# Bias and weights of a graph layer fetched on the queue of the blocks, behind the fifth and sixth block

### What does this kernel compute?

```python
h = maximum(layernorm(x), 0)
A_hat = adj + eye(8192)
d = A_hat.sum(axis=1) ** -0.5
out = x + (d[:, None] * A_hat * d[None, :]) @ h @ W.T + b
```

### What was edited?

SyncE issues W ahead of the load with number 5 (behind the first strip's fifth block) and the bias ahead of number 6 (behind the sixth), in place of W right after the first x and of the bias on GpSimd's queue. x loads are not counted in these numbers.

```diff
+WEIGHTS_AT, BIAS_AT = 5, 6
...
                     sp.dma_start(x_sb[:, i % 2].rearrange("p a d -> p (a d)"), x_v[i]).then_inc(x_loaded[i], 16)
-                    if i == 0:
-                        sp.dma_start(wT_sb[:], wT).then_inc(weights_loaded, 16)
                     continue
                 n = n - sum(load[0] == "x" for load in plan.sequence[:n])
+                if n == WEIGHTS_AT:
+                    sp.dma_start(wT_sb[:], wT).then_inc(weights_loaded, 16)
+                if n == BIAS_AT:
+                    sp.dma_start(bias_sb[:], b[0:1, :].to_broadcast([P, D])).then_inc(bias_loaded, 16)
...
             nc.gpsimd.affine_select(out=ident_sb[:], in_=ident_sb[:], compare_op=ALU.not_equal, fill=1.0, base=0,
                                     pattern=[[-1, P]], channel_multiplier=1).then_inc(ident_ready, 1)
-            pool.dma_start(bias_sb[:], b[0:1, :].to_broadcast([P, D])).then_inc(bias_loaded, 16)
```

### What does the profiler show before the change?

How to read it: one execution, slowest core, us unless ns; L and a number is a source line. 1 busy time by engine, 2 the same in 40 slices (tenths; PEclk the granted TensorE clock), 3 DMA queues, 4 the chain that set the end, 5 groups by cost and what they waited for, 6 DMA issues and landing times.

```text
span 964.7 us, 15721 instructions
## 1 busy us (share of the span) xinstructions
PE 880.6 (91%) x6308; PEld 818.6 (85%) x6308; DVE 535.1 (55%) x559; ACT 556.5 (58%) x982; POOL 118.1 (12%) x173
## 2 busy tenths in 40 slices
PE   0277899899899999999999999999999999999997
PEld 0166899799899999999999998989988888888885
DVE  5262251051141434165333146999988888888885
ACT  2834423325424254628866557854488787787785
POOL 4010200010000101012222103312100000000000
PEclk9999999999999999999999999999999999999999
DMA  9999999999999999999999999899999999999910
GB/s 342 418 421 420 422 418 403 414 416 405 423 416 417 415 415 419 421 420 419 419 422 417 416 420 416 348 414 363 339 423 418 397 387 390 391 385 388 388 69 33
DMA packets 53799, 373.39 MB, mean 387 GB/s; under 512 B 6096, under 2 KB 6224, under 8 KB 9312
## 3 DMA queue, kind: packets, MB, share of 16 engines
q1 hardware_dynamic: 52416, 368.14, 93.8%
q0 software_dynamic: 1312, 4.26, 1.3%
HBM read 368.18 MB, written 4.19 MB: 386 GB/s over the span
## 4 chain that ended last, share of the span: by engine, by line
PE 68%; DMA 27%; ACT 3%; SPq 1%; issue 1%; DVE 0%; POOL 0%; ACTq 0%
PE main_ps L900 33%; DMA block_sb<-adj 14%; PE main_ps L929 11%; PE main_ps L937 11%; PE main_ps L931 10%; DMA guest_sb<-rows_adj 7%; DMA block_sb<-rows_adj 4%; DMA guest_sb<-adj 2%; ACT block_sb L1008 1%; ACT guest_sb L1008 1%; PE turn_ps L946 1%; PE z_ps L878 1%; PE main_ps L910 1%; SPq L732 1%; SPq L729 1%
## 5 line engine op out<-in xcount | busy, mean ns | idle before, releaser
L900 PE MATMUL main_ps<-z_sb,block_sb 128*128 128x129 f32 (+1 forms) x3712 | 432.7, 277 | 21.0 <-DMA block_sb<-adj 20.0
L900 PEld LDWEIGHTS main_ps<-z_sb,block_sb 128*128 128x128 f32 x3712 | 424.8, 193 | 25.5 <-DMA block_sb<-adj 25.1
L1008 ACT ACTIVATE block_sb<-block_sb 128x2048 f32<-128x2048 f32 (+3 forms) x101 | 146.2, 1449 | 186.3 <-DMA block_sb<-rows_adj 186.3
L806 DVE TENSOR_TENSOR low_sb<-block_sb,high_sb 128x1024 fp32r<-128x1024 f32 x174 | 206.0, 1228 | 24.8 <-ACT high_sb L1040 24.3
L778 DVE TENSOR_TENSOR total_sb<-total_sb,main_ps 128x516 f32<-128x516 f32 (+1 forms) x98 | 67.5, 689 | 242.2 <-PE main_ps L900 242.1
L1040 ACT ACTIVATE high_sb<-block_sb 128x1024 fp32r<-128x1024 f32 x174 | 173.9, 1050 | 47.2 <-issue 37.6
L929 PE MATMUL main_ps<-high_sb,zhi_sb 128*128 128x512 f32 x456 | 180.1, 395 | 0.0
L931 PE MATMUL main_ps<-high_sb,zlo_sb 128*128 128x512 f32 x456 | 178.0, 390 | 0.0
L937 PE MATMUL main_ps<-low_sb,zhi_sb 128*128 128x512 f32 x456 | 122.5, 390 | 0.0
L900 PE MATMUL main_ps<-z_sb,guest_sb 128*128 128x129 f32 (+1 forms) x832 | 100.7, 281 | 17.4 <-issue 11.0
L900 PEld LDWEIGHTS main_ps<-z_sb,guest_sb 128*128 128x128 f32 x832 | 98.1, 197 | 18.2 <-issue 11.3
(11 more groups left out here) (55 smaller groups left out, 452.6 us busy)
## 6 DMA issues: line engine op xcount, KB each, us to landing
block_sb<-adj SPq DMA_DIRECT2D x203, 1024.0 KB, 9.1
block_sb<-rows_adj SPq DMA_DIRECT2D x74, 1024.0 KB, 10.4
guest_sb<-adj SPq DMA_DIRECT2D x53, 1024.0 KB, 7.9
guest_sb<-rows_adj SPq DMA_DIRECT2D x17, 1024.0 KB, 9.2
x_sb<-x SPq DMA_DIRECT2D x16, 256.0 KB, 9.6
out<-y_sb POOLq DMA_DIRECT2D x16, 256.0 KB, 4.4
wT_sb<-wT SPq DMA_DIRECT2D x1, 64.0 KB, 2.4
bias_sb<-b POOLq DMA_DIRECT2D x1, 64.0 KB, 7.0
```

The source lines that it names most:

```text
L806: nc.vector.tensor_tensor(low_sb[slot_of[n]][:, 2 * h:2 * h + 2], slot_ap(slot_of[n])[:, 2 * h:2 * h + 2], high_sb[(2 * k + h) % HALVES][: ...
L900: mm = nc.tensor.matmul(stat_tile(pair, c, width), tile[:, a, c * P:(c + 1) * P], z_sb[:, j, a, 0:width], start=first and a == 0 and c % 2 ...
L1008: nc.scalar.activation(piece, piece, ACT.Copy, accum_out=pieces_sb[:, s % 2, a, which:which + 1]).then_inc(pieces_done, 1)
```

### What were the times without the change?

| what | before |
|---|---|
| median of 3 runs | 966.53 us (964.02 to 967.06) |
| profiled execution, own time | 966.45 us |
| its span | 964.7 us |
| TensorE matmul busy | 880.6 us (91%) |
| VectorE / ScalarE / GpSimd busy | 535.1 / 556.5 / 118.1 us |
| DMA moved | 373.39 MB, mean 387 GB/s |
| chain that ended last | PE 68%, DMA 27%, ACT 3% |
| bias load, issue to landing | 7.0 us |
| W load, issue to landing | 2.4 us |

### What happened to the run time?

Run time stayed within half a per cent, down by 0.22%.

| | before | after |
|---|---|---|
| median of 22 runs each | 966.31 us (964.02 to 969.30) | 963.76 us (963.30 to 965.94) |
| ratio, 95% interval | | 0.9978 (0.9970 to 0.9986) |
| profiled execution, own time / span | 966.45 / 964.7 us | 963.42 / 961.5 us |
| TensorE matmul busy | 880.6 us | 879.2 us |

By the ratio the kernel became 2.1 us faster (1.4 to 2.9 us).

What follows compares the result with a forecast made beforehand. The prediction took the blocks' DMA queue as the bound. Its terms, 0.4 us for the issue plus 1.3 us from a cleaner start less 0.5 us for small packets, gave 1.2 us: 966.5 to 965.3 us, range 962.8 to 967.8 us.

Steps and rivals of the forecast that it cites:

- a shift of the stream is a shift of the end: Blocks' DMA queue, whole kernel: whatever shifts the stream of blocks early should shift the end by about as much.
- 0.4 us for W's issue: SyncE's queue at the start: taking W's issue (0.42 us) out from ahead of the first block gains 0.4 us.
- 1.3 us from a cleaner start: First 8 us: of some 3 us lost, 1.3 us comes back without the bias packets; x, W's rows and first latency remain.
- 0.5 us for both small loads among the blocks: Busy block queue: the 128 KB moved later cost 0.5 us (0.3 us by bytes, perhaps 1 us by packets).
- the later arrival costs nothing: W and bias land near 18 to 22 us; TensorE starts at 30.24 us, GpSimd's next work came at 31.56 us.
- The way to a slower end: Small loads each hold the busy queue 1.7 us, nothing won at start: 969.9 us; slower by over 0.3% given 0.10.

### Why the prediction had the time, and not its parts

The time, 963.76 us, lies in the range given (962.8 to 967.8 us, likeliest 965.3), and the outcome held likeliest, a change within 0.3%, came: the change is 0.22%. The sum of the terms had a gain of 1.2 us; the ratio shows 2.1 us (1.4 to 2.9). That it came so near is in part luck: the gain at the start and the cost of the moved loads were both put too low, and the two errors partly cancelled.

The main cause: the two small loads, W and the bias, no longer run ahead of the first block or in its first microseconds. The stream of 1 MB blocks starts at its full rate (434 GB/s from 4 to 6 us, 250 before). The sixteen completions that report the landing of its first block lie 0.43 us apart, where they were 4.24 us apart, and ScalarE starts on the first strip's last row piece 2.47 us earlier (33.55 for 36.02 us). From 450 to 600 us the stream is as full as before (418 GB/s in both), and the lead is still there at the end: the last store is issued 3.20 us earlier.

- **That a shift of the stream is a shift of the end** held. In the seven kernels tried, the last row piece of the first strip came 0.85 to 3.76 us earlier, and the medians fell by 0.8 to 3.5 us, each within 0.5 us of its shift: 1.87 and 2.0 us with only W moved, 0.85 and 0.8 with only the bias moved, 2.47 and 2.55 with both.
- **0.4 us for W's issue** held as such: SyncE issued the first block at 1.18 in place of 1.66 us. But it was taken for all that W's move could bring.
- **1.3 us from a cleaner start, credited to the bias, with W's 512-byte rows among what would remain** is the step that failed. The fifth block, which is ahead of both loads in their new places, landed 4.39 us earlier (at 15.99 in place of 20.38 us), where the terms for the issue and the start made 1.7 us. W's rows move out as well, and at the start they were worth as much as the bias: the fifth block landed at 18.36 us with only W moved and at 18.35 us with only the bias moved, 2.0 us earlier in each. At the end W's move alone brought 2.0 us and the bias's alone 0.8 us (not clear of zero), for the bias costs more in its new place. With W ahead of the first block, VectorE got that block at 10.53 us beside the bias load of the kernel before, and at 8.46 to 8.55 us where no load read one row again and again there, whether one or two small loads preceded it on the queue; with W behind at least one block, at 6.06 to 6.36 us. One block ahead of W was nearly enough: so issued the kernel took 963.86 us.
- **0.5 us for both small loads among the blocks** was mis-sized, and unevenly so. The lead of 4.39 us at the fifth block was 2.47 us at the last row piece, so both together cost 1.9 us. The mean of W's sixteen completions came 0.18 us after that of the block ahead of it, the bias's 1.51 us. When the bias tile was filled from 128 different rows of W in place of one row read 128 times, its 64 KB took 0.19 us, the stretch of 118 GB/s at 18 to 20 us was gone, and the kernel took 962.49 us. So the bias load's repeated row still costs some 1.3 us (1.0 us if each kernel is compared with the kernel before in its own session).
- **That the later arrival costs nothing** held: W landed at 16.2 us, a little ahead of the 18 to 22 us given, and the bias at 20.4 us. GpSimd waited 1.61 us for the bias and had no other work until 29.11 us; TensorE started at 26.29 us and first used W at 38.0 us.
- **The way to a slower end, 1.7 us for each small load in the busy queue and nothing won at the start**, came true by most of its size for the bias (1.51 us) and hardly for W (0.18 us), and the start gained more than both cost.

What no row of the profile's page shows is how the lost time was held: the sixteen completions of a load were out of step. Of the 2.47 us by which the last row piece came earlier, 1.49 us (1.85 less 0.36) is its last completion drawing closer to the mean of its sixteen, and only 0.98 us is the mean itself. In the kernel before, the eleven loads behind the first block on its queue, to the last row piece, all kept a spread of 2.77 to 2.80 us, and each was done only with its last completion. The Trainium skill (DMA: Bandwidth & Descriptors, section "Why a DMA increments its semaphore by 16 and not by 1") says that a DMA runs on up to 16 engines that finish independently, and that only the full count means that all data has landed. The trace agrees: 16 completions for each load, those of the first block 4.24 us apart before and 0.43 us after.

The Trainium skill (DMA: Bandwidth & Descriptors, section "Specifications") gives 512 bytes as the smallest transfer that reaches line rate. This case comes near that for different rows (W's 64 KB in 0.18 us is 364 GB/s, beside the stream's 418 to 434) and not for one row read again and again (64 KB in 1.51 us is 43 GB/s); there the measurement decides.

What stays open: why a small load ahead of the first block puts that block's completions out of step. W's own completions lie 0.5 us apart, but those of the block behind it 2.1 us, with the bias out of the way. The runs show the price and where it is paid, not the mechanism. Nor is it shown apart from the repetition whether it matters that the bias is read from another tensor than W. And the lead is not constant on the way: in the profiled executions the last completions of the matrix's loads were 1.5 us ahead on average from 60 to 100 us and 3.2 us from 300 to 400 us, so that the shift at one place of one execution is no exact measure of the end.

### What carries over to other kernels?

In a kernel that is bound by one stream of large loads, issue the first large load ahead of small ones that nobody needs yet; one large load ahead was enough for most of the gain here. Look at a load's completions and not only at bandwidth: the last of the sixteen decides, and an unevenness from the first microseconds was still there eleven loads later. A row that was broadcast by reading it 128 times from HBM took 1.51 us in the queue of the blocks and held the engines for 1.7 us on GpSimd's queue (26.6 us over 16 engines), where a 1 MB block takes 2.5 us.

### What was not expected of the hardware?

- 128 pieces of 512 bytes from one row took 1.51 us in a full queue, from 128 rows of another tensor 0.19 us. On GpSimd's queue at the start the two loads held the engines for 26.6 against 3.2 us in all.
- Small loads ahead of the first block, none of them reading one row again and again, delayed it by 2.1 to 2.5 us, though W's own completions there came on average only 0.2 us after those of x; a second small load of different rows added almost nothing (8.55 against 8.49 us).
- The spread of completions grew again later in every kernel (for the matrix's loads that landed between 100 and 150 us its median was 3.1 us before and 2.2 us after; between 200 and 250 us 2.6 and 3.2 us), and the lead of the start was there at the end all the same.
